# A table sum shared by VectorE and ScalarE, with its output weights in another memory and its last chunk in three loads

**Profiler page.** How to read it: one execution, slowest core, us unless ns; L and a number is a source line. 1 busy time by engine, 2 the same in 40 slices (tenths; PEclk the granted TensorE clock), 3 DMA queues, 4 the chain that set the end, 5 groups by cost and what they waited for, 6 DMA issues and landing times.

```text
span 725.0 us, 9384 instructions; the slowest of 8 cores (716.3 to 725.0 us)
## 1 busy us (share of the span) xinstructions
PE 565.6 (78%) x3455; PEld 432.6 (60%) x3455; DVE 449.3 (62%) x860; ACT 318.2 (44%) x645; POOL 119.9 (17%) x144
## 2 busy tenths in 40 slices
PE   3345579405899889998876678998799999988996
PEld 3213478102466879865555543998357855778995
DVE  1449500005576899937599996222578646589995
ACT  2625946981225656436465411211223341573650
POOL 0000000002141000024166631000334304100000
PEclk9856589757899999999876679999979999999998
DMA  8996765799800144420000000067200000004200
GB/s 241 302 306 219 273 230 176 248 340 341 290 1 1 59 152 152 172 78 1 0 1 0 0 1 0 19 254 259 80 1 1 2 1 1 0 1 153 77 1 14
DMA packets 9103, 80.64 MB, mean 111 GB/s; under 512 B 1249, under 2 KB 1794, under 8 KB 2050
## 3 DMA queue, kind: packets, MB, share of 16 engines
q1 hardware_dynamic: 9058, 80.04, 32.3%
HBM read 79.80 MB, written 0.23 MB: 110 GB/s over the span
## 4 chain that ended last, share of the span: by engine, by line
PE 36%; DVE 32%; issue 11%; ACT 8%; DMA 6%; POOL 4%; DVEq 1%; ACTq 0%; SPq 0%; PEldq 0%; POOLq 0%; PEld 0%
ACT slot L444 5%; PE bank L295 4%; PE bank L903 4%; DVE wide L1675 4%; DVE arena L2316 4%; DVE arena L2334 4%; DVE split_mem L1677 3%; DMA arena<-in_wo 3%; PE bank L1574 3%; DVE split_mem L1498 3%; DVE split_mem L1676 3%; DVE split_mem L1505 3%; PE bank L1540 2%; PE bank L1808 2%; DMA slot<-in_wte 2%
## 5 line engine op out<-in xcount | busy, mean ns | idle before, releaser
L295 PE MATMUL bank<-resident 128*128 128x512 bf16 (+1 forms) x405 | 110.4, 410 | 38.1 <-DVE arena L2334 19.8
L295 PEld LDWEIGHTS bank<-resident 128*128 128x128 bf16 x405 | 38.7, 104 | 91.3 <-issue 18.6
L1574 PE MATMUL bank<-split_mem 128*128 128x304 f32 x480 | 78.0, 314 | 14.9 <-DVE split_mem L1505 12.2
L1574 PEld LDWEIGHTS bank<-split_mem 128*128 128x128 f32 x480 | 71.7, 197 | 18.2 <-DVE split_mem L1505 14.8
L444 ACT ACTIVATE slot<-slot 128x896 f32<-128x896 f32 x82 | 76.8, 939 | 10.9 <-DMA slot<-in_wte 9.5
L1540 PE MATMUL bank<-split_mem 128*128 128x304 f32 x480 | 76.3, 307 | 1.0 <-ACT wide L1612 1.0
L1540 PEld LDWEIGHTS bank<-split_mem 128*128 128x128 f32 x480 | 70.1, 191 | 2.2 <-ACT wide L1612 1.4
L1677 DVE TENSOR_TENSOR split_mem<-wide,split_mem 128x608 fp32r<-128x608 f32 x48 | 38.1, 793 | 1.7
L1612 ACT ACTIVATE wide<-bank,rest 128x304 f32<-128x304 f32 x48 | 24.3, 515 | 30.8 <-PE bank L1540 28.5
L1612 ACT ACTIVATE wide<-bank,late 128x304 f32<-128x304 f32 x48 | 24.2, 515 | 30.9 <-PE bank L1540 28.8
L1675 DVE TENSOR_TENSOR wide<-wide,bank 128x608 f32<-128x608 f32 x48 | 37.5, 780 | 0.0
(11 more groups left out here) (354 smaller groups left out, 1157.3 us busy)
## 6 DMA issues: line engine op xcount, KB each, us to landing
slot<-in_wte SPq DMA_DIRECT2D x28, 1344.0 KB, 11.0
slot<-in_experts SPq DMA_DIRECT2D x24, 1344.0 KB, 6.8
late<-in_late SPq DMA_DIRECT2D x1, 3168.0 KB, 29.1
arena<-in_wo SPq DMA_DIRECT2D x1, 1728.0 KB, 22.0
rest<-in_rest SPq DMA_DIRECT2D x1, 1281.0 KB, 17.6
arena<-in_patches SPq DMA_DIRECT2D x1, 912.0 KB
arena<-in_w_emb SPq DMA_DIRECT2D x1, 576.0 KB
tower_out<-h SPq DMA_DIRECT2D x2, 96.0 KB, 1.7
```

The costliest lines, as they stand in the source:

```text
L295: nc.tensor.matmul(bank[:, b, first:], constants[:, 0:P], constants[:, first:], start=True, stop=True)
L1574: last = nc.tensor.matmul(bank[:, y, 0:TOKENS], r32(w2[:, f, own:own + P]), r32(x), start=(e == 0 and f == 0 and i in (0, 3)), stop=(e == ...
```

**Starting point.**

| | us |
|---|---|
| median of three runs | 725.03 (724.4 to 725.16) |
| profiled execution | 727.09 |
| its span, slowest core | 725.0 |
| spans of the eight cores | 716.3 to 725.0 |
| busy PE / DVE / ACT / POOL | 565.6 / 449.3 / 318.2 / 119.9 |
| ScalarE's table sums (L444), 82 pieces | 76.8 |
| chain's share: ACT L444 / DMA of W_o / DMA of the table | 5% / 3% / 2% |

**Computes.**

```python
xn = _layernorm(x, ln_w)
avg_wte = jnp.mean(wte, axis=0)
Q = xn[:, None, :, :] * W_qk[None, :, None, :]
attn = softmax(where(causal, einsum('bhse,bhte->bhst', Q, Q) / sqrt(E), -inf))
Vv = xn[:, None, :, :] - avg_wte[None, None, None, :]
out = einsum('bhst,bhte->bhse', attn, Vv) / (1, 2, ..., S)[None, None, :, None]
out = out.transpose(0, 2, 1, 3).reshape(B, S, H * E) @ W_o.T
```

**Patch.** ScalarE takes single pieces instead of whole chunks, at more places of the attention, and skips eleven chunks, which VectorE sums whole: one ahead of the first shift, one in each of three pairs, four behind the sum of W_o and three behind the attention. A chunk's slot is freed by its last sum, without a wait on the engine. W_o lies in the memory of the late constants, so its load is issued right behind chunk 0, and the late constants are loaded only after the attention's last projection. The last chunk comes in three loads: ScalarE sums the first, VectorE the second, and each of them half of the last.

```diff
@@ -69,7 +69,9 @@
 MAGIC = 12582912.0
 CREDITS = 2
 WTE_WARMED = 12
-WTE_SHARED = 2
+WTE_LAST = WTE_CH - 1
+WTE_ON_DVE = (4, 6, 8, 10, 14, 15, 16, 18, 21, 23, 25)
+WTE_DVE_OPEN, WTE_DVE_PAIRS, WTE_DVE_ATTENTION = 1, 4, 8
 GAP = 32
 
 
@@ -175,7 +177,7 @@
         logits_T = sb("logits_T", [P, TPAD])
         wide4 = sb("wide4", [P, 4 * CI * GT])
         wte_tail = sb("wte_tail", [P, WTE_J * WTE_REST])
-        wte_parts = sb("wte_parts", [P, WTE_J, WTE_CH + 1])
+        wte_parts = sb("wte_parts", [P, WTE_J, WTE_CH + 2])
         wte_sum = sb("wte_sum", [P, WTE_J])
         wo_half = sb("wo_half", [P, WTE_J, DIM])
         x_split = sb("x_split", [P, 2, TOKENS])
...
@@ -241,6 +243,7 @@
             return counts[name].at(base)
 
         load_early, load_resident, load_rest, load_late, load_wo = (sem(n) for n in ("load_early", "load_resident", "load_rest", "load_late", "load_wo"))
+        load_last = [sem(f"load_last{j}") for j in range(WTE_J - 1)]
         load_tail, stage_ended, stored = sem("load_tail"), sem("stage_ended"), sem("stored")
         slot_loaded = [sem(f"slot_loaded{b}") for b in range(SLOTS)]
         slot_freed = [sem(f"slot_freed{b}") for b in range(SLOTS)]
@@ -390,6 +393,7 @@
             for x in (logits_T, mean_var, h, kept, staged):
                 ch.step(nc.vector.memset(x[:, :], 0.0))
             ch.step(nc.vector.memset(x_split[:, :, :], 0.0))
+            ch.step(nc.vector.memset(wte_parts[:, :, WTE_CH + 1:], 0.0))
             ch.settle()
             dve.wait_ge(load_early, 16 * EARLY_LOADS)
 
@@ -416,41 +420,60 @@
             for n, source in enumerate(sources):
                 if n >= SLOTS:
                     sp.wait_ge(slot_freed[n % SLOTS], n // SLOTS)
-                sp.dma_start(slot[n % SLOTS][:, :], source).then_inc(slot_loaded[n % SLOTS], 16)
+                if n == WTE_LAST:
+                    for j in range(WTE_J):
+                        own = slice(j * WTE_N, (j + 1) * WTE_N)
+                        sp.dma_start(slot[n % SLOTS][:, own], source[:, own]).then_inc(slot_loaded[n % SLOTS] if j == WTE_J - 1 else load_last[j], 16)
+                else:
+                    sp.dma_start(slot[n % SLOTS][:, :], source).then_inc(slot_loaded[n % SLOTS], 16)
                 if n == 1:
                     sp.dma_start(wte_tail[:, :], t_in["wte_rest"]).then_inc(load_tail, 16)
-                if n == SLOTS - 1:
-                    sp.wait_ge(cnt("patch_sum").sem, cnt("patch_sum").done(TILES - 1))
+                if n == 0:
                     sp.dma_start(layer0.wo.rearrange("p n e -> p (n e)"), t_in["wo0"]).then_inc(load_wo, 16)
                 if n == WTE_CH:
+                    sp.wait_ge(cnt("wo_taken").sem, cnt("wo_taken").done(1))
+                    sp.wait_ge(cnt("wo_total").sem, cnt("wo_total").done(0))
                     sp.dma_start(blobs["late"][:, :], t_in["late"]).then_inc(load_late, 16)
                 if n == WTE_CH - 1:
                     sp.dma_start(blobs["rest"][:, :], t_in["rest"]).then_inc(load_rest, 16)
                     sp.dma_start(w_int8[:, :], t_in["w_int8"]).then_inc(load_rest, 16)
 
-        shared = lambda c: c >= WTE_CH - WTE_SHARED
+        table_chunk = lambda c: slot[c % SLOTS][:, :].rearrange("p (j n) -> p j n", j=WTE_J)
 
 
         class Table:
             def __init__(self, act):
-                self.act, self.c = act, 0
-
-            def take(self, n):
-                added, halved = cnt("wte_added"), cnt("wte_helped")
-                for c in range(self.c, min(self.c + n, WTE_CH)):
-                    act, x = self.act, slot[c % SLOTS][:, :].rearrange("p (j n) -> p j n", j=WTE_J)
-                    act.wait_ge(*loaded(c))
-                    for j in range(WTE_J - shared(c)):
-                        last = nc.scalar.activation(x[:, j, :], x[:, j, :], ACT.Copy, accum_out=wte_parts[:, j, c:c + 1])
-                    last.then_inc(added.sem, 1)
-                    act.wait_ge(added.sem, added.done(c))
-                    if shared(c):
-                        act.wait_ge(halved.sem, halved.done(c - WTE_CH + WTE_SHARED))
-                    act.sem_inc(slot_freed[c % SLOTS], 1)
-                self.c += n
+                self.act, self.c, self.j = act, 0, 0
+
+            def take(self, pieces):
+                for _ in range(pieces):
+                    if self.c == WTE_LAST:
+                        return
+                    x = table_chunk(self.c)
+                    if self.j == 0:
+                        self.act.wait_ge(*loaded(self.c))
+                    last = nc.scalar.activation(x[:, self.j, :], x[:, self.j, :], ACT.Copy, accum_out=wte_parts[:, self.j, self.c:self.c + 1])
+                    self.j += 1
+                    if self.j == WTE_J:
+                        last.then_inc(slot_freed[self.c % SLOTS], 1)
+                        self.j, self.c = 0, self.c + 1
+                        while self.c in WTE_ON_DVE:
+                            self.c += 1
 
             def rest(self):
-                self.take(WTE_CH - self.c)
+                self.take(WTE_J * WTE_CH)
+                x = table_chunk(WTE_LAST)
+                self.act.wait_ge(load_last[0], 16)
+                nc.scalar.activation(x[:, 0, :], x[:, 0, :], ACT.Copy, accum_out=wte_parts[:, 0, WTE_LAST:WTE_CH])
+                self.act.wait_ge(*loaded(WTE_LAST))
+                half = x[:, 2, 0:WTE_N // 2]
+                nc.scalar.activation(half, half, ACT.Copy, accum_out=wte_parts[:, 2, WTE_LAST:WTE_CH]).then_inc(cnt("wte_ended").sem, 1)
+
+
+        def table_dve(dve, chunks):
+            for c in chunks:
+                dve.wait_ge(*loaded(c))
+                nc.vector.tensor_reduce(wte_parts[:, :, c:c + 1], table_chunk(c), AX_X, ALU.add).then_inc(slot_freed[c % SLOTS], 1)
 
 
         def wo_dve(dve, ch):
@@ -486,13 +509,17 @@
 
 
         def off_dve(dve):
-            helped, added = cnt("wte_helped"), cnt("wte_added")
-            for c in range(WTE_CH - WTE_SHARED, WTE_CH):
-                x = slot[c % SLOTS][:, :].rearrange("p (j n) -> p j n", j=WTE_J)
-                dve.wait_ge(*loaded(c))
-                nc.vector.tensor_reduce(wte_parts[:, WTE_J - 1, c:c + 1], x[:, WTE_J - 1, :], AX_X, ALU.add).then_inc(helped.sem, 1)
-            dve.wait_ge(helped.sem, helped.done(WTE_SHARED - 1))
-            dve.wait_ge(added.sem, added.done(WTE_CH - 1))
+            table_dve(dve, WTE_ON_DVE[WTE_DVE_ATTENTION:])
+            x = table_chunk(WTE_LAST)
+            dve.wait_ge(load_last[1], 16)
+            nc.vector.tensor_reduce(wte_parts[:, 1, WTE_LAST:WTE_CH], x[:, 1, :], AX_X, ALU.add)
+            dve.wait_ge(*loaded(WTE_LAST))
+            nc.vector.tensor_reduce(wte_parts[:, 2, WTE_CH + 1:WTE_CH + 2], x[:, 2, WTE_N // 2:], AX_X, ALU.add).then_inc(cnt("wte_third").sem, 1)
+            for b in range(SLOTS):
+                dve.wait_ge(slot_freed[b], len(range(b, WTE_LAST, SLOTS)))
+            for ended in (cnt("wte_ended"), cnt("wte_third")):
+                dve.wait_ge(ended.sem, ended.done(0))
+            dve.sem_inc(slot_freed[WTE_LAST % SLOTS], 1)
             nc.vector.tensor_reduce(wte_sum[:, :], wte_parts[:, :, :], AX_X, ALU.add).then_inc(cnt("wte_total").sem, 1)
             dve.wait_ge(cnt("off_sum").sem, cnt("off_sum").done(0))
             for t in range(TILES):
@@ -836,7 +863,7 @@
         class Tokens12:
             def __init__(self):
                 c, r = Carve(), Carve(rounded)
-                self.wo = c(KD, KT * HEADS, DIM)
+                self.wo = Carve(blobs["late"])(KD, KT * HEADS, DIM)
                 self.a = c(KD, KT, GPAD)
                 self.w2 = c(KD, KT, HEADS)
                 self.kx = [c(KD, 2, KT, HEADS, SEQ) for _ in range(2)]
@@ -995,6 +1022,7 @@
                     expand(u, 0, 0)
                     split(g)
                     expand(u + 1, 1, 1)
+                    table_dve(dve, WTE_ON_DVE[0:WTE_DVE_OPEN])
                     part1(u, 0)
                     part1(u + 1, 1)
                     part2(u, 0)
@@ -1006,12 +1034,14 @@
                         if p + 1 < PAIRS:
                             expand(u + p + 1, p + 1, (p + 1) % 2)
                         part2(u + p, p % 2)
+                        table_dve(dve, WTE_ON_DVE[WTE_DVE_OPEN + p - 1:WTE_DVE_OPEN + p])
                         if p + 1 < PAIRS:
                             part1(u + p + 1, (p + 1) % 2)
 
                 open_(0)
                 group(0)
                 wo_dve(dve, ch)
+                table_dve(dve, WTE_ON_DVE[WTE_DVE_PAIRS:WTE_DVE_ATTENTION])
 
             def act(self, act, ch, table):
                 copied, v_sum, v_in, scored = cnt("tokens_copied"), cnt("v_sum"), cnt("v_in"), cnt("scores_ready")
@@ -1075,22 +1105,24 @@
                         for img in range(2):
                             last = nc.scalar.activation(self.pt[b][:, img].bitcast(F32R), bank[0:G3, 1:4, :].rearrange("p k (h n) -> p (k h) n", n=P)[:, :, img * SLOT:img * SLOT + SEQ], ACT.Copy)
```

(17 more changed lines are left out.)

**After the run.** Faster: a run takes 1.6% less time than it did.

The changed kernel takes 714.55 us (median of four runs, 713.78 to 715.45), the kernel before in the same comparison 725.1 us. The ratio is 0.9842, 95% interval 0.9801 to 0.9883: 1.6% faster, some 11 us. The profiled execution took 713.78 us; its cores span 705.7 to 712.0 us.

The account below looks back on a forecast made before the run. Where the change acts, the table's stream was taken to bound the kernel. The total 18 us sooner, less 1 us for contention, gave 725 - 17 = 708 us, 701 to 715 in 8 of 10 cases.

Parts of the forecast that it names:

- the early load of W_o: Ahead of the attention: output weights no longer wait for the patches, third chunk about 5 us later, first scores near 41.5 us instead of 44.1.
- the four chunks still to be loaded behind the attention: After the attention: first loaded from about 131 us when chunk 19 is freed, about 4 us each, last landing near 148 us.
- VectorE's sums inside the attention: In the attention: three chunks on VectorE before the last shift, 8.7 us, ScalarE's turns shrink; attention ends at 126 us.
- The tail: From the attention's end to the table's total: called the gain, total ready near 149 us instead of 167.1, 18 us less.
- The 1 us set aside for contention later on: After the total: 1 us of the 18 us gain left to contention with the constants and expert weights.

**Why the prediction was right in kind, and 6.5 us too low.**

The prediction said that the kernel waits for the table's stream because ScalarE frees the slots too seldom; that VectorE's eleven chunks would let the transfers run on through the attention; that the attention itself would end about where it did; and that the total of the table would be ready 18 us sooner, at 149 us instead of 167.1, for 708 us in all. Measured were 714.55 us, inside the range of 701 to 715 by half a microsecond: of the 17 us forecast, some 11 came. The cause and its direction were right. Two steps failed: the early load of W_o, which was to bring the first scores 2.6 us sooner and brought nothing, and the four chunks still to be loaded behind the attention, priced at 17 us together, which took 20.7 us.

**The main cause.** The gain comes from VectorE's share of the sums, which frees slots and keeps the DMA running while ScalarE is held up by the attention. With all whole chunks back on ScalarE, W_o still early and the last chunk still in three loads, the kernel took 726.7 us, 0.9973 of the kernel before, and the total was ready at 165.9 us (mean of eight cores), where it is 166.2 before and 154.8 with the share. The DMA share from 100 to 120 us, in core 0 of each, is 0.32 before, 0.39 with that part undone and 1.00 with it. When the attention ends, 19 of the 28 chunks are summed, where it was 16 before and is 16 again with that part undone (counted in the traces: both kernels' slowest cores, and core 0 of the other). Five more lie in the slots by then, so that four are still to be requested instead of seven, and the stretch from there to the total has shrunk from 39.4 to 27.2 us, 12.2 us, of which 0.8 us is given back by an attention that ends later. The total comes 11.4 us sooner and the mean span of the cores is 11.6 us shorter.

With that part undone ScalarE also went back from single pieces to whole chunks at its old places, so no run tells VectorE's help from the finer pieces. The traces do, for the stretch where the DMA used to idle. In core 0 of the changed kernel ScalarE begins nothing on the table between 97.72 and 111.77 us, and it is VectorE that frees slots:

```profile
96.52 8.65 DVE L476 TENSOR_REDUCE wte_parts<-slot 128x3 f32<-128x2688 f32 x3
...
109.74 2.95 DVE L476 TENSOR_REDUCE wte_parts<-slot 128x3 f32<-128x2688 f32 x1 [4.57 <-DMA slot<-in_wte]
...
111.77 0.94 ACT L455 ACTIVATE slot<-slot 128x896 f32<-128x896 f32 x1
```

In core 0 of the kernel before nobody does, from one of ScalarE's pieces to the next:

```profile
99.25 0.94 ACT L444 ACTIVATE slot<-slot 128x896 f32<-128x896 f32 x1
...
113.39 0.94 ACT L444 ACTIVATE slot<-slot 128x896 f32<-128x896 f32 x1
```

What finer pieces without VectorE would bring elsewhere in the attention was not tried.

**W_o first: the wrong chunk.** The prediction held that with W_o in front the third chunk, awaited between the two layer norms, would come 5 us late and the first scores still start at 41.5 us instead of 44.1. Those are times of the slowest core; on average over the cores they start at 43.3 us, 43.0 before. It was the second chunk that mattered. ScalarE has to sum it before the barrier that opens the first layer norm, and it now comes behind W_o: summed from 30.09 us in the slowest core, 20.27 before. The wait for W_o was exchanged for a wait for the table. With W_o behind the third chunk instead the scores start at 37.0 us and the total is ready at 150.1 us; with W_o put back where it was the kernel took 712.3 us, no slower than with it in front. The wait was rightly seen as one of the chain, and the early load bought nothing.

**VectorE's sums inside the attention.** The prediction put three of them, 8.7 us, ahead of the last shift of the scores (the step before a softmax's exponentials), and the attention's end at 126 us, one less than before. The row of VectorE's sums in the changed kernel bears out their size, 2.95 us each. The 2.9 us had been estimated from 1.086 us for 896 columns; plain scaling would have given 3.26, but 448, 896 and 2688 columns took 620, 1086 and 2951 ns, which comes to 1.04 ns a column and some 150 ns beside it:

```profile
L476 DVE TENSOR_REDUCE wte_parts<-slot x11: 2942/2952/2956, 49.0 to 147.9; 128x3 f32<-128x2688 f32 x11
...
DMA to landing us min/median/max: 7.7/14.5/33.5
```

The attention ends at 127.6 us on average (before 126.8), and at 127.2 us with the eleven chunks back on ScalarE. From the first scores to that moment it takes 84.3 us, 83.8 before and 83.1 with the chunks back on ScalarE, so the sums on VectorE cost it about 1 us, where the forecast left 2 us for them: they were no obstacle, as was said. The attention was forecast to end 0.6 us sooner than before and ends 0.8 us later; the first scores, forecast 2.6 us sooner, come 0.3 us later, so the late start is more than the whole of the miss.

By the Trainium skill, "VectorE: DVE Perf Modes", The perf-mode tier table and Specifications, `tensor_reduce` has only the 1x rate, at 0.96 GHz; an estimate from that page, one column a cycle, is 2.8 us for 2688 columns. The trace, with 2.95 us, agrees to about 5%.

**The tail: the term that was mis-sized.** The tail is the stretch from the attention's end to the total. The prediction counted 23 us for it; it is 27.2 us on average. In the changed kernel's slowest core it is 28.1 us, and there the timeline shows the pieces (L1079 ends the attention, L499 is VectorE's copy ahead of the barrier, L455 and L476 are sums, L470 the last half piece):

```profile
129.34 0.42 ACT L1079 ACTIVATE zT<-bank 96x304 f32<-96x304 f32 x1 [9.93 <-PE bank L930]
...
132.07 0.76 DVE L499 COPY wo_half<-bank 128x576 f32<-128x576 f32 x1 [0.85 <-PE bank L493]
132.91 0.95 ACT L455 ACTIVATE slot<-slot 128x896 f32<-128x896 f32 x1 [1.55 <-DVEq L2399]
...
134.79 0.93 ACT L455 ACTIVATE slot<-slot 128x896 f32<-128x896 f32 x1
...
143.54 0.95 ACT L455 ACTIVATE slot<-slot 128x896 f32<-128x896 f32 x1 [2.13 <-DMA slot<-in_wte]
...
147.93 2.96 DVE L476 TENSOR_REDUCE wte_parts<-slot 128x3 f32<-128x2688 f32 x1 [9.08 <-DMA slot<-in_wte]
152.31 0.95 ACT L455 ACTIVATE slot<-slot 128x896 f32<-128x896 f32 x1 [5.86 <-DMA slot<-in_wte]
...
156.46 0.58 ACT L470 ACTIVATE slot<-slot 128x448 f32<-128x448 f32 x1 [0.30 <-DMA slot<-in_wte]
```

First, the 20th chunk (number 19, counted from 0) was taken to be summed and its slot freed 5 us behind the attention. ScalarE starts it at 132.91 us, behind VectorE's copy and the barrier, and frees it at 135.72 us, 6.4 us behind 129.34. Second, the last four chunks were taken to land within 17 us of that, some 4 us each, a figure that came from loads in a full queue (in the slowest core of the kernel before, ScalarE starts the last three chunks at 156.35, 160.54 and 165.07 us, each as it lands, 4.2 and 4.5 us apart). They take 20.7 us. The first of them meets an empty queue and is summed from 143.54 us, 7.8 us after the slot came free; the next ones, issued behind it, come at 147.93 and 152.31 us, 4.4 us apart, and the last at 156.46. So the spacing was about right and the first landing was mis-sized. In the slowest core 3.3 us are lost by the attention's end, 1.4 us by the freeing and 3.7 us by the four last chunks: 8.5 us in all, from 149 to 157.5. That the chunk ahead of the empty queue matters is shown by the kernel in which ScalarE sums it in the attention's last projection: the tail fell to 24.3 us. The 1 us set aside for contention later on was not needed: what follows the total takes 554.5 us on average, 554.7 before.

By the Trainium skill, "DMA: Bandwidth & Descriptors", Anatomy of one DMA — SWDGE (gpsimd) path, a DMA issued from GpSimd has a fixed part of about 2.0 us beside the time of its bytes. The loads here are issued from SyncE. The trace has 7.8 us for a chunk that meets an empty queue and 4.4 us from one to the next in the stream, 3.4 us apart, so the part beside the bytes is larger here.

The split last chunk was not tried alone. In the slowest cores the time from the first sum behind the last landing to the total's is 1.03 us, 2.07 before; the 1 us it brings is argued from them.

Open is what the DMA's idle stretch from 60 to 70 us is worth. Its share is 0.01 there in the slowest core, though ScalarE is busy for only 2.69 us of the 10: the next load waits for a chunk whose three pieces ScalarE takes one at a time, at 59.74, 65.88 and 72.24 us. So a piece at a time, which fills small pauses of ScalarE, also holds a slot for 13 us. No run closed this gap.

**What to carry to other kernels.**

Where a stream runs through a few slots behind another stage, count the chunks that are summed when that stage ends, and who frees the next slot: the end is that moment plus the chunks still to be loaded, and a second engine helps by freeing slots while the first is busy. Here three chunks more were summed by then (19 instead of 16), and the stretch behind it shrank by 12.2 us. Before a transfer is moved to the front of a queue, look for the first thing that any engine awaits before a barrier, since the transfers behind it move back: here that chunk was summed from 30.09 us instead of 20.27. And price the first load after an idle queue by issue to landing, not by the spacing of the loads in a full stream.

**What the runs showed of the hardware that was not expected.**

A load of 1344 KB that found the queue empty took 7.8 us to be usable, while the same load in a full stream follows the one before it by 4.4 us; the shortest time from issue to landing in the changed kernel's slowest core is 7.7 us. The slot came free at 135.72 us, and the DMA share of that core is 0.00 from 136 to 137 us and 0.41 from 137 to 138, so more than one of the 7.8 us passed before the data moved. A DMA that was idle for about 5.5 us of 20 (share 0.80 and 0.65 in core 0) had a price: from the attention to the total that core took 26.4 us, and 22.2 us once the gap was filled. Over the eight cores the difference is 2.8 us on average.
